# Layer 1's scores as two products over 64 rows each, from a key matrix held in 512 columns

## What was changed

The 16 heads are split in two halves of 8. Heads 0 to 7 have their features on partitions 0 to 63, heads 8 to 15 on partitions 64 to 127. The key matrix is now 128x512: column (j, k) holds key k on the 8 partitions of head j and on the 8 partitions of head j+8. For that POOL adds the two halves of `hmask` into `half_heads` (128x8) once at the start, and multiplies `kT` with it. The first score matmul contracts rows 0 to 63 of the queries and of G into the first bank, the second one rows 64 to 127 into the second bank. POOL waits for `half_heads_made` ahead of each key matrix.

```diff
+        self.half_heads_made = sem("half_heads_made")
...
+        half_heads = sb("half_heads", [P, 8])
...
             pool.affine_select(out=hmask[:, :], in_=hmask[:, :], compare_op=ALU.is_ge, fill=0.0, base=7,
                                pattern=[[8, 16]], channel_multiplier=-1).then_inc(s.consts2, 1)
+            pool.wait_ge(s.consts2, 4)
+            pool.tensor_tensor(half_heads[:, :], hmask[:, 0:8], hmask[:, 8:16], ALU.add).then_inc(s.half_heads_made, 1)
...
                         done(pool, s.scores_done, a.tile0 + 2 * b - 3)
-                        src = kT[:, ds(b * KEYS, KEYS)].unsqueeze(1).to_broadcast([P, 16, KEYS])
-                        msk = hmask[:, :].unsqueeze(2).to_broadcast([P, 16, KEYS])
-                        pool.tensor_tensor(G[:, par, :].rearrange("p (h k) -> p h k", h=16), src, msk,
+                        pool.wait_ge(s.half_heads_made, 1)
+                        src = kT[:, ds(b * KEYS, KEYS)].unsqueeze(1).to_broadcast([P, 8, KEYS])
+                        msk = half_heads[:, :].unsqueeze(2).to_broadcast([P, 8, KEYS])
+                        pool.tensor_tensor(G[:, par, 0:BANK].rearrange("p (h k) -> p h k", h=8), src, msk,
                                            ALU.mult).then_inc(s.kbd_made, 1)
...
                             if a.small:
-                                ins = mm(o, qT[:, p, :], G[:, ((r + 2) // 2) % 2, cols])
+                                rows = slice(64 * k, 64 * k + 64)
+                                ins = mm(o, qT[rows, p, :], G[rows, ((r + 2) // 2) % 2, 0:BANK])
```

## What the kernel has to compute

```python
def _L1_xattn_ref(x, y, wq, bq, wk, bk, wv, bv, wo, bo):
    H, D = (16, 8)
    q = (x @ wq + bq).reshape(B, Sq, H, D).transpose(0, 2, 1, 3)
    k = (y @ wk + bk).reshape(B, -1, H, D).transpose(0, 2, 1, 3)
    v = (y @ wv + bv).reshape(B, -1, H, D).transpose(0, 2, 1, 3)
    scores = jnp.einsum('bhqd,bhkd->bhqk', q, k) / jnp.sqrt(D)
    attn = jax.nn.softmax(scores, axis=-1)
    out = jnp.einsum('bhqk,bhkd->bhqd', attn, v)
    return out.transpose(0, 2, 1, 3).reshape(B, Sq, E) @ wo + bo
x = x + tanh(g_xattn[1]) * _L1_xattn_ref(layernorm(x), ctx_768, ...)
```

## Baseline

| what | value |
|---|---|
| median of 3 runs | 1257.62 us (1257.01 to 1258.4) |
| profiled execution: span from first to last instruction | 1256.8 us |
| its own time beside the span | not listed; the median lies 0.8 us above the span |
| PE busy / PEld busy | 1130.8 us (90%) / 807.5 us (64%) |
| DVE busy | 1020.0 us (81%) |
| POOL busy | 776.6 us (62%) |
| ACT busy | 583.6 us (46%) |
| mean granted PE clock | 0.960 of full speed |
| layer 1's scores | from about 203 to 425 us of the span |
| L776, key matrix of a batch | 16 instructions, 30.4 us in all |

### Its profile

The page is one execution under the profiler, slowest core; times in us unless marked ns, Lnnn a source line. Parts: engine busy times, 40 slices in busy tenths (PEclk is TensorE's granted clock), DMA queues, the critical chain, the costliest instruction groups (busy, mean ns, idle before and its releaser), DMA issues. The chain is left out here.

```text
span 1256.8 us, 22986 instructions
## 1 busy us (share of the span) xinstructions
PE 1130.8 (90%) x6949; PEld 807.5 (64%) x6950; DVE 1020.0 (81%) x2218; ACT 583.6 (46%) x1234; POOL 776.6 (62%) x1011
## 2 busy tenths in 40 slices
PE   7999897999999889888899999899999999989653
PEld 5666563666666677866666766678885676656413
DVE  3899755888999867768999999656767999998496
ACT  2555432554444423444455445223435455545465
POOL 2555513765467874429998887872407988896213
PEclk7999997999999989999999999999999999999875
DMA  7995020000000013631111110012601111110002
GB/s 197 375 404 219 1 77 1 1 2 1 2 10 20 22 39 84 161 95 18 18 20 20 19 25 22 31 33 76 171 22 16 20 19 18 20 14 1 1 0 67
DMA packets 82350, 74.12 MB, mean 59 GB/s; under 512 B 10009, under 2 KB 69826, under 8 KB 82114
## 3 DMA queue, kind: packets, MB, share of 16 engines
q1 hardware_dynamic: 65346, 60.13, 14.9%
q0 software_dynamic: 16896, 12.64, 5.8%
HBM read 26.97 MB, written 45.78 MB: 58 GB/s over the span
## 5 line engine op out<-in xcount | busy, mean ns | idle before, releaser
L767 POOL TENSOR_TENSOR arena<-arena,zinv 128x1024 f32<-128x1024 f32 (+1 forms) x128 | 238.8, 1865 | 56.4 <-DVE zinv L1296 56.0
L1934 PEld LDWEIGHTS OX<-arena,pT 128*128 128x128 f32 x1792 | 209.8, 191 | 56.5 <-issue 55.9
L1934 PE MATMUL OX<-arena,pT 128*128 128x128 f32 x1792 | 229.7, 280 | 10.9 <-ACT pT L1038 7.5
L1272 DVE TENSOR_REDUCE nmax<-S 128x16 f32<-128x1024 f32 (+1 forms) x128 | 139.7, 1091 | 38.0 <-PE S L1934 28.0
L1934 PE MATMUL S<-arena,xT 128*128 128x512 f32 (+1 forms) x320 | 161.4, 603 | 1.1 <-ACT arena L1018 0.8
L2130 PE MATMUL PT<-ident,arena 128*128 128x128 f32 x896 | 123.8, 278 | 16.5 <-POOL arena L767 16.1
L2130 PEld LDWEIGHTS PT<-ident,arena 128*128 128x128 f32 x896 | 98.2, 141 | 62.4 <-POOL arena L767 50.1
L1292 DVE TENSOR_REDUCE zsum<-arena 128x16 f32<-128x1024 f32 (+1 forms) x128 | 137.7, 1075 | 0.0
L1038 ACT ACTIVATE pT<-PT 128x512 f32<-128x512 f32 x224 | 123.5, 598 | 27.3 <-PE PT L2130 26.8
L1283 DVE TENSOR_TENSOR arena<-S,nmax 128x1024 f32<-128x1024 f32 (+1 forms) x128 | 136.0, 1062 | 0.0
L977 ACT ACTIVATE arena<-arena 128x1024 f32<-128x1024 f32 (+1 forms) x128 | 120.9, 945 | 21.7 <-DVE arena L1283 21.1
(11 more groups left out here) (348 smaller groups left out, 2353.3 us busy)
## 6 DMA issues: line engine op xcount, KB each, us to landing
x_sorted<-q_in SPq DMA_DIRECT2D x37, 387.0 KB, 11.7
y_sorted<-q_in SPq DMA_DIRECT2D x37, 384.0 KB, 9.1
arena<-x_sorted SPq DMA_DIRECT2D x62, 129.0 KB, 2.3
y_sorted<-arena SPq DMA_DIRECT2D x62, 128.0 KB, 2.1
x<-in_x SPq DMA_DIRECT2D x4, 512.0 KB, 8.5
out<-x SPq DMA_DIRECT2D x8, 256.0 KB, 2.3
x<-y_sorted,pos POOLq DMA_INDIRECT x96, 3.4
moe_flat<-in_L_gate_up_T SPq DMA_DIRECT2D x1, 1280.0 KB, 7.1
```

The lines of the kernel that those rows point to most:

```text
L767: pool.tensor_tensor(pr, pr, z, ALU.mult).then_inc(s.probs_done, 1)
L1272: dve.tensor_reduce(nmax[:, p, 0:H], sc, AX.X, ALU.max, negate=True).then_inc(s.max_done, 1)
L1934: return pe.matmul(out, lhsT, rhs, start=start, stop=stop)
```

## A guess before measuring

PE was taken to bound layer 1's calm stretch, DVE its routing stretch, with no engine full in the opening. Gains of 1.7 + 7.0 + 5.1 = 13.8 us gave span 1243.0, time 1243.8 us; range 1240 to 1250.

## Measured

Run time went down by 1.0%.

The changed kernel takes 1245.65 us (median of 4 runs, 1244.79 to 1246.43) where the kernel before took 1258.01 on the same chip (4 runs, 1257.01 to 1259.59): a ratio of 0.9898, interval 0.9884 to 0.9913. The forecast was 1243.8 us, its range 1240 to 1250: faster, and inside the range. The profiled execution of the changed kernel took 1245.79 us and its span is 1244.0, 12.8 less than the 1256.8 before; the sum had said 13.8.

A forecast was written before the change was run, and what follows sets the result against it.

The forecast's parts named there:

- Score product, 0.72 us saved per tile: PE, layer 1 attention: two side-by-side pairs replace four passes, saving 0.62 us in odd steps, 0.81 in even, mean 0.72.
- an array that drains at both edges: PE's score product: if each tiling switch waited out one whole small matmul, a tile would save 0.54 us.
- The first rival: PE's score products do not run side by side; four passes stay, plus a surcharge: 1255.5 us, chance 0.06.
- Calm stretch, 7.0 forecast: Layer 1, 226 to 314 us: 7.0 of DVE's 8.7 us of waiting come off, bounds 4.5 and 8.7.
- the second rival: Calm stretch: DVE waits for the output product instead of scores, 4.2 of 8.7 us stay: 1246.3 us, chance 0.12.
- Key matrix on POOL, 5.1 forecast for six: Routing stretch, 314 to 423 us: key matrix 0.85 us shorter, six move DVE's chain, 5.1 us, bounds 3 and 5.7.
- ten key matrices worth 0: Ten of 16 shortened key matrices, where DVE got past POOL or POOL was ahead, gain 0; 0.85 us each if uncovered.
- the upper bound of 5.7: POOL's key matrix: gain reaches 5.7 us if a DMA issue standing behind a key matrix also moves up.
- Opening, 1.7 forecast: Layer 1, 203 to 226 us: 1.0 us from the first scores, 0.7 from the second tile; bounds 0 and 2.5.
- Third rival, the clock: Calm stretch: with fewer passes PE's clock falls to half in part; two pairs of tiles give 1265.6 us, chance 0.05.
- a sign of being wrong: Listed signs: four separate starts 0.43 us apart, clock below 1.00 between 226 and 423, or long L1238 output-product waits.
- From span to time: Whole kernel: the timed runs' median lies 0.8 us above the span, so span 1243.0 us becomes 1243.8.

The follow-up runs named there:

- the run with one row group: Against the changed kernel, both score products contract rows 0 to 63, so heads 8 to 15 get no scores of their own; 1266.45 us, ratio 1.0076 to the kernel before.
- the key matrix alone: Against the changed kernel, both products contract all 128 rows with the same 512-column key matrix; 1250.5 us, ratio 0.9955 to the kernel before.
- the row split alone: Against the changed kernel, the key matrix stays at 1024 columns and each 64-row product reads its own 512; 1252.39 us, ratio 0.9977 to the kernel before.

## Afterwards

### Why the prediction was right, and which terms were mis-sized

The direction, the size and both mechanisms were right. That the sum came within 1 us of the span's gain (13.8 against 12.8) is in part luck: the opening and the calm stretch gave 2.7 us less than forecast, and 1.2 came from a place that was put at nothing. By its steps:

- **Score product, 0.72 us saved per tile: the mechanism right, the saving 0.56.** The pairs run side by side, and the whole from the first matmul to the router's product takes 1.06 us where 1.01 was forecast; the router's product behind it takes another 0.11 more (0.32 in place of 0.21). So a tile saves 0.16 us less. The price of changing the division of the array, taken from the value product, was that much too small at the far edge, and the saving lies near the 0.54 us that the prediction gave for an array that drains at both edges. The first rival (no overlap) is excluded by the run with one row group, 1.91 us.
- **Calm stretch, 7.0 forecast: 5.7.** The listed wait for scores fell by exactly those 7.0 us, but 0.85 of them lie ahead of the stretch (the first wait, 2.34 to 1.49), so 6.1 fell inside it. The forecast also left out two other changes, which cancel: DVE waits 1.6 us less for the output product (the second rival, of longer waits there, did not come), and L1258 is held up 1.6 us longer by POOL's L771. The remaining 0.4 are gaps of 0.09 us that now stand where the waits were. The hold-up is what the forecast, which let the whole 7.0 come off the stretch, had not reckoned with.
- **Key matrix on POOL, 5.1 forecast for six: 5.1 measured, by luck to the digit, since two errors cancelled.** L1258 in the six places fell by 0.86 each, as forecast, 5.2 us. But "ten key matrices worth 0" was wrong for two: a seventh in the routing stretch (L1253 at 370.56 took 2.12 us; its counterpart now takes 1.46, 0.7 less; it was held up by an L767 that POOL began late, behind a key matrix and two DMA issues, the case that the upper bound of 5.7 allowed for), and the first of all, which held L1307 for 1.91 us at 193.76 and now holds L1312 for 1.06 at 192.39. That gave most of the 1.2 us at the end of layer 0, since the key matrix alone gave 1.1 there and the row split alone nothing. The second one in the opening also holds DVE less (1.76 to 0.90 us), but DVE then waits that much longer for the scores. Against the gains stand two falls of the clock, which took 1.1 us of the routing stretch back: without them it is 6.2 us shorter than before, of which the seven L1258 are 5.8.
- **Opening, 1.7 forecast: 0.3.** The shorter first product came, 1.7 us less of waiting, and the three tiles after it took 1.3 us longer (18.8 to 20.1), with 10.2 us at half clock behind the first product. The forecast had named this danger and charged 0.7 for it, and counted 0.7 of gain on the second tile, which did not come. Over all profiles the opening gained nothing that can be told from its spread (22.2 to 24.8 us with the short products, 22.6 and 24.0 without).
- **Third rival, the clock.** It appeared, in small: twice 3.4 us in the routing stretch (a clock below 1.00 between 226 and 423 was named as a sign of being wrong), and longer half clock in the opening. It did not show in the calm stretch, where PE stayed busy 97% of the time (79.82 of 82.20) and not 94%: its busy time fell by 6.5 us there and not by 10.1.
- **From span to time.** 0.8 us were added to the span by the median of three runs; the profiled execution here took 1.8 us more than its span. That is half of the difference between 1243.8 and 1245.65; the other half is the span's 12.8 in place of 13.8.

The Trainium skill (TensorEngine Tiling (Array Packing), PSUM Bottleneck) warns that copying out of PSUM may become the bottleneck after tiling has made TensorE four times faster. Here the score product became 1.6 to 1.7 times faster (1.06 us in place of 1.72 and 1.82). The calm stretch agrees in so far as the limit passed to an engine that reads PSUM: DVE is busy 80.16 of 82.20 us, and of the 7.3 us that PE could give back there (13 tiles at 0.56) 5.7 came off the time. But only 35 of DVE's 80 us are instructions that read PSUM (the maximum and the subtraction of the scores, and the addition of the output); that reading PSUM is the limit is not shown.

What stays open: why the falls of the clock in the routing stretch come in one run and not in another with the same code and the same idle time of PE there, why the clock stays at half longer in the opening with products over 64 rows, and what makes executions of one program differ by up to 13 us (1241.29 to 1254.08).

### What to carry to other kernels

Price a shortened operation by stretches, and in each ask which engine is late there: by itself PE's saving of 6.6 us in the routing stretch was worth 0.3, with POOL's delay gone 1.9, and 0.86 us on POOL was worth all of itself wherever DVE stood blocked behind it. When a wait disappears, look at what the released engine arrives at next, and count delays inside busy instructions too (their mean duration against the shortest of the group). A shorter matmul at a place where the clock is low can lose its gain to the clock; keep PE at work ahead of that place rather than behind it.

### What was not expected of the hardware

Two float32 products on one row group cost 1.91 us, somewhat more than on 128 rows (1.72 and 1.82 in the earlier trace rows): rows left unused gave no time back. Twelve matmuls of ones in the right place at the end of layer 0, with those of the opening, made layer 1's start 5.4 us faster than in the first profile of the changed kernel (2.2 ahead of the first scores, 3.2 in the opening), while the matmuls of ones in the opening without them gave between 1.2 us gained and 3.1 lost.
